# Attention scores straight from each head's 32 rows of q and k, with one maximum for two heads

## What was changed

The zero-padded `kz` and its DMA copies go. A score matmul now contracts over the head's own 32 rows of `qs` (or `q2`) and `ks`, and the two heads of a pair follow each other on different rows and in different banks. The first scores of two heads lie in one tensor of two banks, and one reduction takes the maximum of both; there is one such tensor, so that pair 1 waits for the maximum of pair 0, and pair 0 of the next unit for that of pair 1. The small PSUM tiles for values and transposes move from the score banks to `ps_qk`, where the projections are. The order inside a step changes on all three engines: ScalarE takes the exponents of pair 0, the copies of `o_sb` and `q2`, and then those of pair 1; TensorE puts the first scores of pair 0 between the second scores, runs both halves of the values together, and transposes the result of unit c - 1 at the end of its step rather than at the start of the next. The weights are no longer loaded between the copies but in groups of four, each after a count of `stacks_done`.

```diff
-        kz = nc.alloc_sbuf_tensor_at("kz", [P, 4, 4, L], F32R, offset=w_at + (E - 1) * EW * 4)
+        ks = nc.alloc_sbuf_tensor_at("ks", [P, 4, L], F32R, offset=last_at + 16 * L)
...
-        bank = [stack.enter_context(nc.psum_tensor(f"bank{i}", [P, 512], F32)) for i in range(2)]
+        ps_s = stack.enter_context(nc.psum_tensor("ps_s", [P, 2, 512], F32))
...
-        ps_v = bank[1][:, 0:L]
-        ps_t = bank[0][:, 0:L]
+        ps_v = ps_qk[:, 0, :]
+        ps_t = ps_qk[:, 1, :]
...
-                for h in range(4):
-                    rows = slice(32 * h, 32 * h + 32)
-                    src = ks[rows, c % 2, :].bitcast(F32)
-                    sp.dma_start(kz[rows, slot, h, :].bitcast(F32), src).then_inc(kz_in[slot], 16)
...
+            for part in range(parts):
+                if part % 4 == 0:
+                    sp.wait_ge(S["stacks_done"], part // 2 + 2)
+                sp.dma_start(w_sb[:, part * WP:(part + 1) * WP], wts[part]).then_inc(S["w_in"], 16)
...
# ScalarE, step c
+                if is_unit(c):
+                    exponents(p, c, 0)
                 if is_unit(c - 1):
...
                     nc.scalar.copy(o_sb[:, v % 2, :], ps_o).then_inc(S["o_done"], 1)
                 add_maxima(p, c)
+                move_values(p, c)
+                if is_unit(c):
+                    exponents(p, c, 1)
...
# VectorE
-            def maxima(p, v, h):
+            def maxima(p, v, pair):
+                reach(dve, "s_done", 16, p, 2 * v + pair + 1)
+                V.tensor_reduce(mraw[:, v % 2, 2 * pair:2 * pair + 2, :], ps_s[:].rearrange("p h (k f) -> p h k f", k=2),
                                 AX, ALU.max).then_inc(S["max_done"], 1)
...
# TensorE
-            def scores(p, v, h):
+            def scores(p, v, pair):
+                reach(pe, "max_done", 16, p, 2 * v + pair)
+                reach(pe, "stacks_done", 8, p, v + 1)
                 for qc in range(2):
-                    ins = mm(turn_bank(v, h)[:, qc * L:(qc + 1) * L], lhsT=qs[:, v % 4, qc * P:(qc + 1) * P],
-                             rhs=kz[:, v % 4, h, :], start=True, stop=True)
+                    for i in range(2):
+                        rows = slice(64 * pair + 32 * i, 64 * pair + 32 * i + 32)
+                        ins = mm(ps_s[:, i, qc * L:(qc + 1) * L], lhsT=qs[rows, v % 4, qc * P:(qc + 1) * P],
+                                 rhs=ks[rows, v % 4, :], start=True, stop=True)
...
             def scores_t(p, v, pair):
-                for h in (2 * pair, 2 * pair + 1):
-                    for kc in range(2):
-                        ins = mm(ps_st[:, h, kc * L:(kc + 1) * L], lhsT=kz[:, v % 4, h, kc * P:(kc + 1) * P],
-                                 rhs=q2[:, v % 2, :], start=True, stop=True)
+                for kc in range(2):
+                    for h in (2 * pair, 2 * pair + 1):
+                        rows = slice(32 * h, 32 * h + 32)
+                        ins = mm(ps_st[:, h, kc * L:(kc + 1) * L], lhsT=ks[rows, v % 4, kc * P:(kc + 1) * P],
+                                 rhs=q2[rows, v % 2, :], start=True, stop=True)
...
# TensorE, the new order of step c
                 if is_unit(c):
                     scores_t(p, c, 0)
+                if is_unit(c + 2):
+                    scores(p, c + 2, 0)
                 if is_unit(c):
                     scores_t(p, c, 1)
                 if is_unit(c - 1):
                     values_of(v, 0)
+                    values_of(v, 1).then_inc(S["pv_done"], 1)
                 if is_unit(c + 1):
...
+                if is_unit(c + 2):
+                    scores(p, c + 2, 1)
...
                 if is_unit(c + 5):
                     project(p, c + 5)
+                if is_unit(c - 1):
+                    for qc in range(2):
+                        ins = nc.tensor.transpose(ps_o[:, qc * P:(qc + 1) * P], o_sb[:, v % 2, qc * P:(qc + 1) * P], ident)
```

More of the change, by code:

```diff
@@ L109, in build @@
         w_sb = sb("w_sb", [P, E * EW])
-        kz = nc.alloc_sbuf_tensor_at("kz", [P, 4, 4, L], F32R, offset=w_at + (E - 1) * EW * 4)
+        last_at = w_at + (E - 1) * EW * 4
+        qs = nc.alloc_sbuf_tensor_at("qs", [P, 4, L], F32R, offset=last_at)
+        ks = nc.alloc_sbuf_tensor_at("ks", [P, 4, L], F32R, offset=last_at + 16 * L)
+        q2 = nc.alloc_sbuf_tensor_at("q2", [P, 2, L], F32R, offset=last_at + 32 * L)
         head_sb = sb("head_sb", [P, NHEAD])
@@ L189, in build @@
         gate_sb = c_of("gate").rearrange("p (k e) -> p k e", k=2)
-        bank = [stack.enter_context(nc.psum_tensor(f"bank{i}", [P, 512], F32)) for i in range(2)]
+        ps_s = stack.enter_context(nc.psum_tensor("ps_s", [P, 2, 512], F32))
+        bank = [ps_s[:, i, :] for i in range(2)]
         ps_st = stack.enter_context(nc.psum_tensor("ps_st", [P, 4, 512], F32))
@@ L220, in build @@
         names = ("w_in head_in cst_in x_first cx_first x_in cx_in xn2_out out_done "
-                 "kz_zero identr_done ones_set gates_done lob_done casts_done xn_stat xn_aggr xn_eps root_done xn_rstd "
-                 "xn_done cxr_done proj_done lo_done stacks_done s_done s3_done max_done mxh_done mx_done mT_done "
+                 "identr_done ones_set gates_done lob_done casts_done xn_stat xn_aggr xn_eps root_done xn_rstd "
+                 "xn_done cxr_done proj_done lo_done stacks_done s_done max_done mxh_done mx_done mT_done "
                  "q2_done st_done exp_done v_done vt_done pv_done o_done oT_done rec_done norm_done aT_done att_done x1_done "
@@ L233, in build @@
         S = {n: sem(n) for n in names}
-        kz_in = [sem(f"kz_in{r}") for r in range(4)]
         y_in = [sem(f"y_in{t}") for t in range(NT)]
@@ L242, in build @@
         LOOPS = 2
-        STEPS_TAIL = range(22, 36)
+        STEPS_TAIL = range(22, 35)
         def unit_steps(eng, step):
@@ L261, in reach @@
                 eng.wait_ge(S[name], per8 * p + count)
[L263 to L269, removed]
         def proj_psum(v):
@@ L311, in _ @@
             sp.dma_start(cst[:], consts).then_inc(S["cst_in"], 16)
[L313 to L317, removed]
-                for h in range(4):
-                    rows = slice(32 * h, 32 * h + 32)
-                    src = ks[rows, c % 2, :].bitcast(F32)
-                    sp.dma_start(kz[rows, slot, h, :].bitcast(F32), src).then_inc(kz_in[slot], 16)
[L324 to L332, removed]
-            parts = (E - 1) * W_PARTS
[L335 to L346, removed]
+            rest = cx_sb[:, L:].rearrange("p (t l) -> p t l", l=L)
+            sp.dma_start(rest, cx_v[:, 1:, :]).then_inc(S["cx_in"], 16)
+            parts = (E - 1) * W_PARTS
+            for part in range(parts):
+                if part % 4 == 0:
+                    sp.wait_ge(S["stacks_done"], part // 2 + 2)
+                sp.dma_start(w_sb[:, part * WP:(part + 1) * WP], wts[part]).then_inc(S["w_in"], 16)
             sp.wait_ge(S["st_done"], 2 * NU)
@@ L450, in add_maxima, with exponents @@
                     nc.scalar.copy(q2[:, v % 2, :], ps_m).then_inc(S["q2_done"], 1)
+            def exponents(p, c, pair):
+                reach(act, "st_done", 16, p, 2 * c + pair + 1)
+                if pair == 0:
+                    reach(act, "pv_done", 8, p, c - 1)
+                nc.scalar.activation(
+                    es[:, c % 2, 2 * pair:2 * pair + 2, :, :].rearrange("p h k q -> p (h k q)"),
+                    ps_st[:, 2 * pair:2 * pair + 2, :].rearrange("p h f -> p (h f)"),
+                    ACT.Exp, scale=float(D) ** -0.5).then_inc(S["exp_done"], 1)
             def move_values(p, c):
@@ L618, in step @@
                 o_v = ps_o.rearrange("p (k h d) -> p k h d", k=2, h=4)
-                tile = (c - 6) // 4
+                turned, summed = (c - 5) // 4, (c - 6) // 4
                 if c == NU:
@@ L628, in step @@
                         layernorm_out(t)
-                if c == NU + 2:
-                    for t in range(NT - 3, NT - 1):
-                        layernorm_out(t)
                 if is_unit(c + 2):
                     maxima(p, c + 2, 0)
-                if is_unit(c - 2):
-                    reach(dve, "oT_done", 8, p, c - 1)
-                    V.reciprocal(rec[:, c % 2, :, :], o_v[:, :, :, D]).then_inc(S["rec_done"], 1)
-                if is_unit(c + 2):
-                    maxima(p, c + 2, 1)
-                if is_unit(c - 2):
-                    v = c - 2
-                    reach(dve, "rec_done", 8, p, v + 1)
-                    half = on[:, (v // 4) % 2, :, (v % 4) * 32:(v % 4) * 32 + 32].rearrange("p k (h d) -> p k h d", d=D)
-                    V.tensor_tensor(half, o_v[:, :, :, 0:D],
-                                    rec[:, v % 2, :, :].unsqueeze(3).broadcast_to([P, 2, 4, D]),
-                                    ALU.mult).then_inc(S["norm_done"], 1)
[L651 to L657, removed]
                 if is_unit(c + 4):
@@ L664, in step @@
                     reach(dve, "st_done", 16, p, 2 * v - 6)
-                    if c + 2 >= 0:
```

(131 more changed lines are left out.)

14 lines of the change are left out of this document (1 added, 13 removed).

## The computation

```python
x = x + jnp.tanh(g_xattn[0]) * _L0_xattn_ref(_layernorm(x, axis=-1), ctx_2048, Wq, bq, Wk, bk, Wv, bv)
x = x + jnp.tanh(g_ffn[0]) * _L0_ffn_ref(_layernorm(x, axis=-1), gate_w, w1, w2, w3)

# _L0_xattn_ref: x1, x2 are (16, 64, 256), attention runs over the 256 columns, 8 heads of 8 channels
scores = jnp.einsum('bhqd,bhkd->bhqk', q, k) / sqrt(8)
attn = jax.nn.softmax(scores, axis=-1)
out = jnp.einsum('bhqk,bhkd->bhqd', attn, v)

# _L0_ffn_ref: 1024 tokens of 256, 8 experts of width 704, the best two of each token
h = jax.nn.silu(xt @ w1[e].T) * (xt @ w3[e].T)
y = y + combine[:, e:e + 1] * (h @ w2[e].T)
```

## The kernel as it stood

| what | value |
| --- | --- |
| median of three runs | 401.06 us (400.62 to 402.01) |
| the profiled execution's own time | 401.72 us |
| span of its trace | 399.9 us |
| busy over the span: TensorE, VectorE, ScalarE | 344.5, 267.1, 161.6 us |
| busy from 80 to 120 us: TensorE, VectorE, ScalarE | 40.00, 35.83, 29.36 us |
| granted clock from 5 to 20, 20 to 40, 80 to 120 us | 0.83, 0.87, 1.00 |

### Its profile

How to read it: one execution, slowest core, us unless ns; L and a number is a source line. 1 busy time by engine, 2 the same in 40 slices (tenths; PEclk the granted TensorE clock), 3 DMA queues, 4 the chain that set the end, 5 groups by cost and what they waited for, 6 DMA issues and landing times.

```text
span 399.9 us, 8048 instructions
## 1 busy us (share of the span) xinstructions
PE 344.5 (86%) x2423; PEld 259.0 (65%) x2424; DVE 267.1 (67%) x702; ACT 161.6 (40%) x333; POOL 51.3 (13%) x67
## 2 busy tenths in 40 slices
PE   3379999999999999969158999999999999999910
PEld 2277777777777777647035666777767777677610
DVE  4858889898988988846826555555555665555516
ACT  2337777777777777665002112211112212211210
POOL 5000000000000000000030111112212211112200
PEclk9779999999999999997559999999999999999965
DMA  6535544444444441017000101000010010000137
GB/s 213 192 121 175 157 140 136 147 139 142 138 141 138 139 143 28 16 34 298 0 26 5 37 27 29 26 28 26 28 39 26 26 39 26 26 26 26 26 88 258
DMA packets 19483, 34.73 MB, mean 87 GB/s; under 512 B 3616, under 2 KB 13856, under 8 KB 19456
## 3 DMA queue, kind: packets, MB, share of 16 engines
q1 hardware_dynamic: 17584, 29.28, 23.3%
q0 software_dynamic: 1872, 5.11, 4.3%
HBM read 25.59 MB, written 4.59 MB: 75 GB/s over the span
## 4 chain that ended last, share of the span: by engine, by line
PE 77%; DMA 8%; DVE 6%; issue 4%; SPq 2%; ACT 2%; POOL 0%; DVEq 0%; POOLq 0%; ACTq 0%
PE bank L1062 12%; PE ps_qk L1079 11%; PE ps_st L1062 9%; PE bank L882 8%; PE ps_x L898 8%; PE ps_st L891 8%; DMA work_a<-xn_dram,gidx 4%; PE ps_qk L934 4%; PE ps_qk L935 3%; PE ps_st L1071 3%; PE ps_x L1002 2%; PE ps_x L952 2%; PE ps_x L1040 2%; PE ps_x L1052 1%; DMA kz<-ks 1%
## 5 line engine op out<-in xcount | busy, mean ns | idle before, releaser
L614 DVE TENSOR_REDUCE mraw<-bank 128x2 f32<-128x512 f32 x128 | 84.5, 677 | 6.9 <-PE bank L882 6.1
L882 PE MATMUL bank<-kz,qs 128*128 128x256 f32 x256 | 59.1, 326 | 8.8 <-DMA kz<-ks 6.1
L484 ACT ACTIVATE work_a<-ps_st 128x1024 f32<-128x1024 f32 x64 | 62.9, 1023 | 4.3 <-PE ps_st L891 4.3
L1079 PE MATMUL ps_qk<-w_sb,work_a 128*128 (+1 forms) x228 | 56.8, 386 | 1.3 <-issue 0.8
L1062 PE MATMUL bank<-w_sb,work_a 128*128 x152 | 55.2, 488 | 2.6 <-DVE work_a L806 2.1
L882 PEld LDWEIGHTS bank<-kz,qs 128*128 128x128 f32 x256 | 40.5, 193 | 17.4 <-issue 4.2
L1062 PE MATMUL ps_st<-w_sb,work_a 128*128 x152 | 48.1, 458 | 0.0
L773 DVE TENSOR_TENSOR work_b<-cst,pos 128x2048 bf16<-128x2048 f32 x21 | 48.0, 2285 | 0.0
L526 ACT ACTIVATE work_a<-bank 128x352 f32<-128x352 f32 x19 | 8.8, 463 | 91.1 <-PE bank L1062 91.1
L1079 PEld LDWEIGHTS ps_qk<-w_sb,work_a 128*128 128x128 f32 (+1 forms) x228 | 40.4, 190 | 8.1 <-issue 3.7
L891 PE MATMUL ps_st<-q,kz 128*128 128x256 f32 x256 | 38.2, 292 | 0.0
(11 more groups left out here) (129 smaller groups left out, 450.4 us busy)
## 6 DMA issues: line engine op xcount, KB each, us to landing
w_sb<-in_wts SPq DMA_DIRECT2D x28, 544.0 KB, 3.8
kz<-ks SPq DMA_DIRECT2D x128, 32.0 KB, 1.9
w_sb<-in_wts SPq DMA_DIRECT2D x1, 2176.0 KB, 9.5
work_a<-y_dram SPq DMA_DIRECT2D x8, 256.0 KB, 5.2
xn_dram<-cx_sb SPq DMA_DIRECT2D x8, 128.0 KB, 4.1
out<-x_sb SPq DMA_DIRECT2D x8, 128.0 KB, 2.1
x_sb<-in_xin SPq DMA_DIRECT2D x1, 896.0 KB, 7.4
cx_sb<-in_ctx SPq DMA_DIRECT2D x1, 896.0 KB, 6.0
```

What stands on the lines that cost most here:

```text
L484: nc.scalar.activation(es[:, c % 2, 2 * pair:2 * pair + 2, :, :].rearrange("p h k q -> p (h k q)"), ps_st[:, 2 * pair:2 * pair + 2, :].rea ...
L614: V.tensor_reduce(mraw[:, v % 2, h, :], turn_bank(v, h)[:].rearrange("p (k f) -> p k f", k=2), AX, ALU.max).then_inc(S["max_done"], 1)
L882: ins = mm(turn_bank(v, h)[:, qc * L:(qc + 1) * L], lhsT=qs[:, v % 4, qc * P:(qc + 1) * P], rhs=kz[:, v % 4, h, :], start=True, stop=True)
L1079: ins = mm(ps_y, lhsT=hT[0:FB[k], j % 2, k, :], rhs=w_sb[0:FB[k], bass.ds(e * EW + UPW + ((j % 2) * 3 + k) * L, L)], start=(j % 2 == 0 and ...
```

## Timing with the edit

The kernel now needs 4.0% more time.

The kernel became slower: 417.49 us, the median of four runs (416.03 to 418.56), against 401.08 us before, a ratio of 1.040 with an interval of 1.036 to 1.044. The profiled execution took 416.82 us, its span is 414.7 us. The forecast was 378 us.

The account below looks back on a forecast made before the run. TensorE was taken to set the attention's pace, VectorE close behind and the limit after the change. From 401 us, 17 us less in the units and 6 us less at the head gave 378 us, between 367 and 392 us.

Parts of the forecast that it names:

- First term: TensorE in an attention unit: score matmuls of two heads on different rows overlap, about 0.95 us less, leaving 3.8 us.
- Second term: VectorE in a unit: paired reductions cut its work from 4.27 to about 3.95 us; it becomes the limit, unit 4.2 us.
- Third term: Head before unit 0: without the copies of k and their 5.52 us wait, second scores begin some 6 us earlier.
- Nothing changes behind the units: The expert part, after the attention units, was taken as untouched, with no time gained or lost.
- The strongest slower way: Attention units: heads do not overlap, scores and maxima wait for each other, 5.1 us a unit, 406 us; slower given 0.05.

## Looking back

### Why the prediction was wrong

**The kernel became slower because the new order of a step (with its shared bank and one score tensor) makes the units longer, and because the score matmuls over 32 of the 128 rows, which should pay for that, let TensorE's clock fall.** From the second scores of the first unit to those of the last (31 steps) the kernel before took 147.6 us. The changed kernel with its score matmuls over all 128 rows, at a clock of 1.00, took 163.6 us; the old order with 128 rows and without the copies of k took 147.2 us, so that the order alone costs 16.4 us (one execution each; over 128 rows the scores mix the heads, and only the times of the units are read). With 32 rows the new order took 160.8 us. In it the half-clock stretches lengthen ten of the 31 steps by 9.1 us in sum; at full clock it would be 160.8 - 9.1 = 151.7 us, by this estimate. So the 32 rows save 11.9 us and lose 9.1 us of it to the clock. Against the kernel before, the units are 4.1 us longer without the clock's part and 13.2 us longer with it, and the clock is the largest single part of the 14.8 us by which the traced span grew.

That the 32 rows lower the clock is shown in both orders. The 32 rows alone, in the old order, held the clock at its lower level (1.2 of 2.4 GHz) through all units with TensorE busy for 40.00 of 40 us, and the kernel took 525.0 us. The same kernel with 128 rows ran at 1.00 in the units, and so did the changed kernel with 128 rows, waits and all. Extra full-row matmuls in the changed kernel's idle time brought the clock back to 1.00 from about 42 us to the end of the units and the time from 417.5 to 411.4 us; the profiled execution had a longer half-clock stretch at the start (units 1 and 2 took 12.6 us against 9.5 us), so the gain is less than 9 us, and the kernel was still 2.9% slower than before. The prediction never asked what the change does to the clock: its time of a unit is from a stretch at 1.00, and it kept it.

The Trainium skill (page "TensorE: Matmul & The Clock Gate", Part 1) says that a monitor sets the clock by how busy the array has been. The runs here agree that work brings the clock back, as the extra matmuls did; but the busy share of the profile does not tell the clock: TensorE was busy for 40.00 of 40 us at half clock, with 32 rows in the old order, and for 35.86 of 40 us at full clock, with 128 rows in the new.

Step by step, with the profiled spans:

- *First term, heads on different rows overlap, and TensorE's work falls by 0.95 us in a unit.* Right in kind: eight second and four first scores go by in 0.68 us (88.44 to 89.12 us in the changed kernel), and took 0.95 + 0.47 us before. The Trainium skill (page "TensorEngine Tiling (Array Packing)", Key Properties) says that tiles work independently and that a change of the tiling mode drains the engine; the trace agrees with the first by those 0.68 us, and with the second at least in kind: from a 128-row transpose to a 32-row score it is 0.37 us, with 128 rows on both sides 0.14 us.
- *Second term, VectorE becomes the limit and, with 0.25 us of waits, a unit takes 4.2 us.* This step failed. Steps without a tile's transposes or values (plain steps) take 4.12 us, so the size of the VectorE term was good (two reductions of 1.22 us for four of 0.66 us). But every second step carries a tile's transposes or values, and these took 5.72 and about 6.5 us, against 5.1 and 5.31 us before. The tile's small matmuls share the projections' bank now. In a step with transposes the projection waited 1.16 us for VectorE's `att`, the scaled tile; `att` waited behind a 1.22 us maximum, and VectorE in turn waited 1.44 us for the transposes behind the projection. In a step with values TensorE waited 0.79 us for the first maximum, as there is one score tensor and VectorE had a tile's sums ahead of it, 0.28 us for `ks`, and 0.65 us ahead of the projection. The forecast spread VectorE's work of four steps evenly and put all waits at 0.25 us a unit; no run shows that figure, and TensorE's waits were 0.18 us in a plain step, 1.3 us in one with transposes and 1.7 us in one with values. At full clock the 31 steps would take the 151.7 us above, 4.89 us each, more than the 4.76 us before. With the extra matmuls holding the clock, moving `att` ahead of the second maximum took the step with the transposes from 5.72 to 5.20 us.
- *Third term, the head gives 6 us.* It gave 3.1 us to the start of unit 0's second scores (25.23 us). The first maximum runs at 14.52 us already; the ten microseconds between the two are a chain over TensorE, at half clock from 15 to 25 us, and VectorE, which the forecast did not lay out.
- *Nothing changes behind the units.* It grew by 4.7 us. From the last unit's second scores to the first normalized tile it takes 8.2 us (186.02 to 194.20 us) against 4.75 us, as VectorE divides unit 31 ahead of it now; the stretch from there to the last logits takes 11.45 us against 8.84 us, where the clock is at half from the start.
- *The strongest slower way* was priced at 406 us, by heads that do not overlap and one score tensor whose scores and maxima wait for each other. The heads do overlap; the wait for the maximum is there, but in the steps with values (0.79 us) and not in every unit. The fallen clock was not among the ways to a slower time.

Forecast to measurement: 31 x (4.89 - 4.2) = 21 us in the tile's steps, 9 us of clock, 3 us of the head, 5 us behind the units, 38 of the 39 us. So the gain that was forecast for the units went into the tile's steps, which at full clock end 4.1 us behind the kernel before; most of the rest by which the time ended above the one before is the clock's 9.1 us.

What stays open: why the old order with 32 rows never came back to full clock within the units while the changed kernel did after each fall, and how much of the 4.7 us behind the units is order and how much clock. Of the 16.4 us that the new order costs, only the place of `att` was tried by a run; how the rest divides between the shared bank, the one score tensor and the order on VectorE is read from the trace and not shown, and the values' step (6.5 us) was not taken apart by a run.

### What to carry to other kernels

Score matmuls cut to a quarter of the rows took less time here (twelve of them 0.68 us instead of 1.42 us), but TensorE may then run at half clock for all its work, the untouched matmuls too (with the 32-row scores in the old order one matmul of the projection took 0.71 us, against 0.38 us before): look at the granted clock of the stretch before and after, beside the busy share, and if it falls, compare with the same order over all rows. That run also prices a new order by itself, which here cost 16.4 us. Price a step by its kinds, not by the mean: work that comes once in four steps made its step 0.6 us (transposes) or about 1.2 us (values) longer here, while plain steps became 0.4 us shorter. Put a short operation that another engine waits for ahead of a long one: `att` ahead of the 1.22 us maximum took 0.52 us off its step.

### What the hardware did that was not expected

- Half clock with TensorE busy for 40.00 of 40 us, from 40 us to the end of the units, and 1.00 with 35.86 of 40 us busy: the first has scores over 32 rows in the old order, the second over 128 rows in the new.
- More work, less time: one 128x256 matmul over all rows in every unit took the kernel with 32-row scores in the old order from 525.0 to 444.9 us.
- At full clock that order is no faster with 32 rows: 5.57 us for a plain step with the 0.43 us extra matmul, against 4.52 us with 128 rows. From a 128-row transpose to a 32-row score it was 0.37 us at one place in a step, against 0.14 us with 128 rows on both sides; the sum of such changes over a step was not measured by itself, and waits for VectorE's maximum are a part of the step too.
